# Block products with other sums in three PSUM banks, attention placed between the feed-forward products, and operands turned by DMA

**Trace summary.** One profiled execution on the slowest core, in us unless ns is written; L12 is line 12 of the kernel. 1 busy time (PEld: TensorE's weight loads), 2 busy tenths in 40 slices (PEclk: granted clock), 3 DMA queues, 4 the chain that ended last, 5 costly groups with the idle time before them and its releaser, 6 DMA issues.

```text
span 2856.5 us, 38796 instructions; the slowest of 8 cores (2842.9 to 2856.5 us)
## 1 busy us (share of the span) xinstructions
PE 2607.4 (91%) x12579; PEld 1222.1 (43%) x12579; DVE 1873.8 (66%) x2596; ACT 1076.3 (38%) x1465; POOL 103.8 (4%) x178
## 2 busy tenths in 40 slices
PE   2999997999999999999718999979999999999997
PEld 1444454444444444444313444544444444444443
DVE  5555566577656766777745555675677567667777
ACT  3222264244354445442132222542443544354421
POOL 0000000000010001000000000000000100010000
PEclk9999966999999999999958999669999999999999
DMA  5222201422174237325862222014222642273257
GB/s 149 74 89 89 74 31 60 177 104 89 60 174 129 83 81 175 126 87 178 255 143 70 83 87 87 31 60 158 110 87 74 155 140 89 80 178 126 87 188 242
DMA packets 74497, 325.59 MB, mean 114 GB/s; under 512 B 5625, under 2 KB 38448, under 8 KB 42560
## 3 DMA queue, kind: packets, MB, share of 16 engines
q0 software_dynamic: 24384, 172.11, 20.3%
q1 hardware_dynamic: 48640, 142.62, 15.2%
q10 hardware_dynamic: 1280, 8.39, 1.3%
HBM read 186.78 MB, written 67.11 MB: 89 GB/s over the span
## 4 chain that ended last, share of the span: by engine, by line
PE 85%; DVE 6%; DMA 4%; issue 3%; ACT 2%; SPq 0%; DVEq 0%; ACTq 0%; POOL 0%; POOLq 0%
PE p L500 41%; PE pb L500 39%; DMA st<-scr 2%; PE pb L612 1%; PE p L643 1%; PE pb L649 1%; PE p L624 1%; DVE bn L800 1%; PE p L641 1%; ACT xn_b L1032 1%; DMA raw<-wq 1%; DVE asum L859 1%; DMA xbuf<-x 1%; DVE xres L785 0%; DVE xres L783 0%
## 5 line engine op out<-in xcount | busy, mean ns | idle before, releaser
L500 PE MATMUL pb<-X,wdf 128*128 128x512 bf16 x2720 | 598.5, 379 | 1.1 <-ACT snap L950 1.0
L500 PE MATMUL p<-X,wdf 128*128 128x512 bf16 x2720 | 598.2, 379 | 0.0
L913 ACT ACTIVATE wc<-raw,zp_t 128x2048 bf16<-128x2048 bf16 (+1 forms) x136 | 264.6, 1946 | 372.3 <-PE pb L500 319.2
L500 PEld LDWEIGHTS pb<-X,wdf 128*128 128x128 bf16 x2720 | 266.0, 98 | 322.5 <-issue 2.1
L500 PEld LDWEIGHTS p<-X,wdf 128*128 128x128 bf16 x2720 | 266.1, 98 | 320.9 <-issue 0.2
L679 DVE TENSOR_TENSOR wdf<-raw 128x3072 bf16<-128x3072 bf16 (+1 forms) x200 | 344.2, 1721 | 37.5 <-DMA raw<-wd 20.6
L681 DVE TENSOR_TENSOR wdf<-raw 128x2048 bf16<-128x2048 bf16 (+1 forms) x200 | 239.6, 1198 | 0.0
L691 DVE TENSOR_TENSOR snap<-snap,snap 128x512 f32<-128x512 f32 x200 | 138.2, 691 | 142.2 <-ACT snap L954 142.2
L694 DVE TENSOR_TENSOR snap<-snap,snap 128x512 f32<-128x512 f32 x200 | 138.5, 693 | 128.9 <-ACT snap L958 122.1
L500 PE MATMUL pb<-act,wdf 128*128 128x512 bf16 x880 | 199.4, 383 | 15.0 <-DVE xres L783 13.0
L500 PE MATMUL p<-act,wdf 128*128 128x512 bf16 x880 | 195.6, 379 | 13.2 <-DVE xres L783 8.5
(11 more groups left out here) (157 smaller groups left out, 2930.2 us busy)
## 6 DMA issues: line engine op xcount, KB each, us to landing
raw<-wg POOLq DMA_DIRECT2D x44, 1024.0 KB, 5.3
raw<-wu POOLq DMA_DIRECT2D x44, 1024.0 KB, 5.1
scr<-st POOLq DMA_DIRECT2D x32, 1024.0 KB, 8.7
raw<-wd POOLq DMA_DIRECT2D x32, 896.0 KB, 7.6
raw<-wq SPq DMA_DIRECT2D x16, 1024.0 KB, 5.8
raw<-wk SPq DMA_DIRECT2D x16, 1024.0 KB, 5.3
raw<-wv SPq DMA_DIRECT2D x16, 1024.0 KB, 5.3
raw<-wo SPq DMA_DIRECT2D x16, 1024.0 KB, 5.6
```

The source lines that it names most:

```text
L500: ins = e.matmul(bank[un.u % 2], weights(un, k, j), operand(un, name, j), start=(first and j == 0), stop=(j == un.nj - 1), skip_group_chec ...
L913: e.activation(view(WC[u % 2], 0, [[n, 2], [1, n]]), view(RAW["ef"][u % 2], 0, [[3 * n, 2], [1, n]]), AF.Identity, bias=zp_t[:]).then_inc( ...
```

**Starting point.**

- median of 3 runs: 2866.6 us
- profiled execution, slowest core (core 0): 2856.5 us (cores: 2842.9 to 2856.5 us)
- TensorE busy: 2607.4 us, 91%
- VectorE busy: 1873.8 us, 66%
- ScalarE busy: 1076.3 us, 38%
- mean granted TensorE clock, core 0: 0.940
- HBM read, written: 186.78 MB, 67.11 MB

**Computes.**

```python
# x [2, 8192, 2048]; D = 2048, 16 heads of 128, HID = 5632
xn = layernorm(x)
q, k, v = (xn @ W.T).reshape(B, S, 16, 128)      # W = Wq, Wk, Wv; q and k get rope,
                                                 # which cancels inside one token; q's heads are permuted
probs = softmax(einsum('bshd,bstd->bsht', q, k) / sqrt(128))
attn  = einsum('bsht,bstd->bshd', probs, v).reshape(B, S, 2048) @ Wo.T
W8    = lambda wq, s: (wq - 128) * s[:, None]
ffn   = (silu(xn @ W8(wq_gate, s_gate).T) * (xn @ W8(wq_up, s_up).T)) @ W8(wq_down, s_down).T
out   = x + attn + ffn
```

**Change tried.** The seven products use other sums (Winograd's form): four sums of weight blocks instead of five, and results gathered in three PSUM banks a unit, with one copy out by ScalarE and five additions by VectorE. That leaves two of the eight banks for attention. Units are software-pipelined: the last four products of one unit stand between the first three of the next. Attention runs in 43 batches of 24 tokens in slots between the products of the first group's gate and up units; the mask is a minimum on VectorE after the exponential, and the row sum comes from a column of ones beside V. V is computed with tokens as rows (tokens stationary, weights moving), stored to DRAM and read back by head; the attention output is stored to DRAM and read back turned by DMA. The second chunk's layer norm runs between units of the first, and its rows are turned by DMA too. Residual and result meet in DRAM: x is copied to y there, and the result is added by DMA. Weights of the k, q and Wo units, and all 8-bit weights, are loaded on the sync queue.

```diff
--- before
+++ after
+B11, B22, B21, T1, T3, T2, T4 = range(7)
...
     for c in range(NCH):
+        for kind in ("v", "k", "q"):
+            for op in range(8):
+                unit(kind, c, op)
+        for j in range(8):
+            unit("gate", c, 0, 0, j)
+            unit("up", c, 0, 0, j)
+        unit("gate", c, 0, 1, 0)
         for op in range(8):
+            unit("fa", c, op, 0)
+        unit("up", c, 0, 1, 0)
+        unit("gate", c, 0, 1, 1)
+        unit("up", c, 0, 1, 1)
+        for op in range(8):
+            unit("wo", c, op)
+        for j in range(2, 7):
+            unit("gate", c, 0, 1, j)
+            unit("up", c, 0, 1, j)
+        unit("gate", c, 0, 2, 0)
+        for op in range(8):
+            unit("fa", c, op, 1)
+        unit("up", c, 0, 2, 0)
+        for j in range(1, 7):
+            unit("gate", c, 0, 2, j)
+            unit("up", c, 0, 2, j)
+        for op in range(8):
+            unit("fz", c, op, 2)
...
-    scr = nc.dram_tensor("scr", [NCH, 8, 128, 2048], F32).ap()
+    scr = nc.dram_tensor("scr", [NCH, 8, 4, 128, 512], F32).ap()
+    v_d = nc.dram_tensor("v_d", [NCH, CH, D], BF16).ap()
+    at_d = nc.dram_tensor("at_d", [NCH, CH, D], BF16).ap()
+    xn_d = nc.dram_tensor("xn_d", [CH, D], BF16).ap()
...
+        def turn_attention(c, tb, k, name):
+            o = AOFF[name] * 512
+            e.dma_start_transpose(view(AO, o, [[512, 8], [1, 512]]),
+                                  at_d[c, tb * 512:(tb + 1) * 512, k * 1024:(k + 1) * 1024]).then_inc(s_at[2 * tb + k], 16)
+        def turn_rows(tb, k, name):
+            e.dma_start_transpose(view(X7, name * 4096, [[512, 8], [1, 512]]),
+                                  xn_d[tb * 512:(tb + 1) * 512, k * 1024:(k + 1) * 1024]).then_inc(s_x7[2 * tb + k], 16)
...
+            for un in UNITS[c * PER + 8:(c + 1) * PER]:
+                if un.kind == "fa" and un.g == 0 and un.op == 5:
+                    e.wait_ge(p_av, NB * (c + 1))
+                    for k in range(3):
+                        e.wait_ge(s_o[k], 16 * len([t for t in range(NB * (c + 1)) if t % 3 == k]))
+                    turn_attention(c, 0, 0, B11)
+                    turn_attention(c, 1, 1, B22)
+                if un.kind == "wo" and un.op == 0:
+                    e.wait_ge(p_m3, the("fa", c, 7, 0).u + 1)
+                    turn_attention(c, 1, 0, T3)
+                    turn_attention(c, 0, 1, B21)
+                if un.kind == "fz" and un.op == 3 and c + 1 < NCH:
+                    e.wait_ge(p_m3, the("up", c, 0, 2, 6).u + 1)
+                    e.wait_ge(s_xn, 16 * 8)
+                    turn_rows(1, 0, T3)
+                    turn_rows(0, 0, B11)
+                    turn_rows(1, 1, B22)
+                    turn_rows(0, 1, B21)
+                    load_vw(0, 0)
+                    load_vw(0, 2)
+                load_w(un)
...
+        def load_vt(c, b):
+            t = NB * c + b
+            n = len(groups(b))
+            g = 3 * b
+            src = v_d[c].rearrange("(g i) (h d) -> (i h) g d", i=8, d=128)[:, g:g + n, :]
+            e.dma_start(view(VT, t % 4 * 480, [[160, n], [1, 128]]), src).then_inc(s_vt[t % 4], 16)
+        def store_o(c, b):
+            t = NB * c + b
+            n = len(groups(b))
+            g = 3 * b
+            e.wait_ge(a_o, t + 1)
+            dst = at_d[c].rearrange("(g i) (h d) -> (i h) g d", i=8, d=128)[:, g:g + n, :]
+            e.dma_start(dst, OB[t % 3][:, 0:n * 128].rearrange("p (g d) -> p g d", d=128)).then_inc(s_o[t % 3], 16)
...
+        def keep_partial(un, k):
+            if un.kind == "fa" and un.g == 0:
+                e.dma_start(scr[un.c, un.op, k], ST[k][:]).then_inc(s_st[k], 16)
             else:
+                e.dma_start(scr[un.c, un.op, k], ST[k][:], accum_op=ALU.add).then_inc(s_st[k], 16)
...
+            if u is not None and u.kind == "k":
+                r = u.c * CH + u.op * 128
+                e.dma_start(dy[r:r + 128, :], dx[r:r + 128, :]).then_inc(s_yc, 16)
...
+        def m7(un):
+            e.wait_ge(v_u2, un.u + 1)
+            if un.kind == "v":
+                e.wait_ge(v_w3, 2 * (set_of(un) + 1))
+            product(un, 7, BB[un.u % 2], False).then_inc(p_m7, 1)
+        def m2(un):
+            e.wait_ge(a_snap, un.u + 1)
+            if un.kind == "v":
+                e.wait_ge(s_vw[un.op // 4][1], 16 * (un.c + 1))
+            else:
+                wait_c1(e, un)
+            product(un, 2, BA[un.u % 2], False).then_inc(p_m2, 1)
+        def m4(un):
+            e.wait_ge(v_u3, un.u + 1)
+            product(un, 4, BB[un.u % 2], False).then_inc(p_m4, 1)
+        def m3(un):
+            e.wait_ge(v_c22, un.u + 1)
+            if un.kind == "v":
+                e.wait_ge(v_w4, 2 * (set_of(un) + 1))
+            else:
+                e.wait_ge(v_s4, un.r + 1)
+            product(un, 3, BD[un.u % 2], False).then_inc(p_m3, 1)
...
+        def scores(c, b):
+            t = NB * c + b
+            if b == 0:
+                last = the("q", c, 7)
+                e.wait_ge(a_q, 24 * (c + 1))
+                e.wait_ge(v_c12, last.u + 1)
+                if c == 0:
+                    e.wait_ge(a_scl, 3)
+                else:
+                    e.wait_ge(a_y, 16 * c)
+            if t > 0:
+                e.wait_ge(a_exp, t)
+            for k, g in enumerate(groups(b)):
+                ins = e.matmul(PE_[:, k * 128:(k + 1) * 128], Kb[:, g * 128:(g + 1) * 128],
+                               Qb[:, g * 128:(g + 1) * 128], start=True, stop=True, skip_group_check=True)
+            ins.then_inc(p_sc, 1)
+        def times_v(c, b):
+            t = NB * c + b
+            e.wait_ge(v_pm, t + 1)
+            e.wait_ge(s_vt[t % 4], 16 * (t // 4 + 1))
+            if t > 0:
+                e.wait_ge(a_o, t)
+            for k, g in enumerate(groups(b)):
+                ins = e.matmul(PF_[:, k * 129:(k + 1) * 129], PB[t % 6][:, k * 128:(k + 1) * 128],
+                               VT[:, t % 4 * 480 + k * 160:t % 4 * 480 + k * 160 + 129],
+                               start=True, stop=True, skip_group_check=True)
+            ins.then_inc(p_av, 1)
...
+            between(p, 0)
             if w is not None:
+                m7(w)
+            between(p, 1)
+            if u is not None:
+                m1(u)
+            between(p, 2)
+            if w is not None:
+                m2(w)
+            between(p, 3)
+            if u is not None:
+                m6(u)
+            between(p, 4)
+            if w is not None:
+                m4(w)
+            between(p, 5)
+            if u is not None:
+                m5(u)
+            if w is not None:
+                m3(w)
...
+        def s23(un):
+            n = un.nj * 128
+            wait_c0(e, un)
+            e.wait_ge(v_s1, un.r + 1)
+            if un.prev is not None:
+                e.wait_ge(p_m6, un.prev.u + 1)
+            a = c_off(un, 2)
+            e.tensor_tensor(view(WR, a, [[s_off(un, 1) - a, 2], [1, n]]), view(WR, a, [[s_off(un, 0) - a, 2], [1, n]]),
+                            view(WR, c_off(un, 0), [[0, 2], [1, n]]), ALU.subtract).then_inc(v_s23, 1)
+        def s4(un):
+            n = un.nj * 128
+            wait_c1(e, un)
+            e.wait_ge(v_s23, un.r + 1)
+            if un.prev is not None:
+                e.wait_ge(p_m3, un.prev.u + 1)
+            o = s_off(un, 2)
+            e.tensor_tensor(WR[:, o:o + n], WR[:, c_off(un, 1):c_off(un, 1) + n],
+                            WR[:, s_off(un, 1):s_off(un, 1) + n], ALU.subtract).then_inc(v_s4, 1)
...
+        def attn_sums(c, q):
+            if q == 0:
+                for k in range(4):
+                    e.wait_ge(s_at[k], 16 * (c + 1))
+            def part(name):
+                o = AOFF[name] * 512 + q * 2048
+                return AO[:, o:o + 2048]
+            n = 8 * c + 4 * q
+            e.tensor_tensor(part(T1), part(T3), part(B11), ALU.subtract).then_inc(v_at, 1)
+            e.wait_ge(v_at, n + 1)
+            e.tensor_tensor(part(T3), part(T3), part(B22), ALU.subtract).then_inc(v_at, 1)
+            e.tensor_tensor(part(T2), part(B22), part(T1), ALU.subtract).then_inc(v_at, 1)
+            e.wait_ge(v_at, n + 3)
+            e.tensor_tensor(part(T4), part(B21), part(T2), ALU.subtract).then_inc(v_at, 1)
...
+        def get_u2(un):
+            s = un.u % 2
+            e.wait_ge(p_m6, un.u + 1)
+            e.wait_ge(a_snap, un.u + 1)
+            e.tensor_tensor(U2S[s][:], M1S[s][:], BB[s][:], ALU.add).then_inc(v_u2, 1)
+        def get_u3(un):
+            s = un.u % 2
+            e.wait_ge(p_m7, un.u + 1)
+            e.tensor_tensor(U3S[:], M1S[s][:], BB[s][:], ALU.add).then_inc(v_u3, 1)
+        def get_c22(un):
+            e.wait_ge(p_m5, un.u + 1)
+            e.wait_ge(v_u3, un.u + 1)
+            take(un, 3, U3S[:], BD[un.u % 2][:])
+        def get_c21(un):
+            e.wait_ge(p_m4, un.u + 1)
+            take(un, 2, M1S[un.u % 2][:], BB[un.u % 2][:])
+        def get_c12(un):
```

(283 more changed lines are left out.)

1501 lines of the change are left out of this document (699 added, 802 removed).

**Forecast.** TensorE was taken as the bound: floor 2415 us, plus short matmuls 71, start 40 and 15, end 20, boundaries 20, attention stalls 32, turned loads 20, together 2633 us; predicted 2635 us, range 2570 to 2740 us.

**Effect.** The edit cost 6.7% of the run time.

| | median | range of the undisturbed runs | ratio to the kernel before |
|---|---|---|---|
| kernel before | 2869.6 us | | |
| changed kernel | 3062.4 us | 3050.0 to 3071.0 us | 1.067, 95% interval 1.064 to 1.071 |

The change makes the kernel 6.7% slower, where 8% faster was forecast. The profiled execution of the changed kernel has a span of 3052.8 us on its slowest core.

The account below looks back on a forecast made before the run.

Parts of the forecast that it names:

- The step that failed: Attention units: 11 us of ScalarE work against 12.3 us of products, 1 us of stalls in each of 32 units, 32 us.
- The floor: TensorE's product matmuls over the whole kernel: 10,976 at 220 ns each, 2415 us, unchanged by the change.
- The start: Kernel start: about 40 us until the first products, 15 us more because layer norm paces the first four units.
- its term for short matmuls: On TensorE, some 900 short matmuls and transposes that remain, at 79 ns each, 71 us.
- chunk boundary: Boundaries between groups and chunks, 20 us.
- end: The end of the kernel, 20 us.
- The way in which the time could end on the other side: Turned loads ten times a plain 5.8 us, holding up weight loads: about 2930 us; slower by over 0.3% given 0.06.

**Why the prediction was wrong.**

**The main cause.** The kernel became 6.7% slower because the attention was put between the products with its steps on VectorE and ScalarE in the wrong place in their queues. The V product of a batch needs the bank that ScalarE's scaled copy of the batch before must empty, and that copy needs VectorE's reciprocal. The reciprocal stood behind an addition that waits for the product just begun, so the chain (reciprocal 0.17 us, copy 0.88 us, and other work queued before them, 3.0 us in the case shown) began only when that product had ended, and TensorE, which had nothing between, waited. The same happened to the exponential, which stood behind a copy, an output or a centring of weights. With these steps moved ahead of the waiting instruction, and nearly nothing else changed, the kernel took 2809 us instead of 3062, and turned from 6.7% slower to 2.1% faster than before. With the attention as one piece, and no product between its batches, it took 2877 us, about as long as the kernel before.

**What such a stall costs.** Of the 187.5 us that the first chunk's attention window takes beyond its products, 119 us are waits and some 14 us attention's own short matmuls. The remaining 55 us are mostly products at a lower clock: the window's granted clock is 0.84. Eight matmuls of a product take 1.89 us in the timeline where the clock is full. After a gap of 2.92 us they take 3.28:

```profile
620.14 0.33 PE L841 MATMUL pe<-Qb,Kb 128*128 128x128 bf16 x3 [2.92 <-ACT p_b L1360]
...
620.46 3.28 PE L685 MATMUL pa<-X,wr 128*128 128x512 bf16 x8
```

They run for most of that time at the lower of the two levels, 1.2 instead of 2.4 GHz. This does not follow each gap at once: the product right behind the gap of 3.01 us at 605.7 still took 1.89 us, and it was after one more gap, of 2.06 us, that 16 matmuls took 5.30 us instead of 3.62. With the queues in order the granted clock in the window is 0.95, and the same count gives 30 us of waits and 15 us for the clock. So in these windows a gap on TensorE is paid about one and a half times: once idle, and half again in the products behind it.

**The step that failed.** The forecast took the attention units by their sums: 11 us of ScalarE's work for 12.3 us of products, so 1 us of stalls a unit, 32 us in all. The sum was somewhat low. In the first window ScalarE was busy for 170 us, which is 12.1 us for each unit's 56 product matmuls, and these are worth 12.0 us; 27 us of it are 21 table loads that the forecast did not have. But that is not what cost the time, since with the steps moved ahead nearly the same 166 us of ScalarE's work fit in 228 us instead of 356. A sum of busy times is a bound only where the steps may move against each other. Here each slot has a deadline, the end of one product of 1.7 us, and what counts is what stands ahead of the step in its own queue. Beyond their products the 32 units took 378 us, of which 241 us were waits; with the 32 us and some 40 us for the attention's short matmuls the forecast had 72. That is 306 us of the miss of 427 us (3062 against 2635). The forecast named the single bank each for scores and outputs beside its 32 us of stalls, and gave no working for them: it did not walk one slot through the queues.

**The other terms.** The floor had the right count, 10,976 product matmuls, and a price slightly too high: at 214.6 ns rather than 220 they are 2355 us, 60 us less than forecast. The start was mis-sized. At 192.0 us TensorE had done 472 product matmuls, worth 101 us, so the start cost 91 us (9 of them transposes, which the forecast had in its term for short matmuls), where 55 were forecast; the kernel before had paid 80 us for its layer norm and then ran almost without a gap (293.7 busy of 295 us). The first product starts at 27 us instead of 80, of which 18.4 us are the wait for the first normalised rows, and later ones wait for rows and their sums (16.1, 8.7 and 7.0 us are the largest entries). Not forecast at all were the six copies of x into y, issued within 3 us because nothing in their queue waited: two gaps of 31 and 25 us. With each copy made to wait for the first product of its own unit, the kernel took 3006 and 3014 us, about 50 us less. Another 50 us were left in that run as 48 waits of 6 us at most for the sums of weight blocks, of which the kernel before had less than 1 us; why these sums come late was not tested. Together these give back what hiding the second layer norm saved (81 us before): with the attention left out the changed kernel takes 2684 us, and the kernel before, less its 197 us of attention, 2673. How the rest divides between chunk boundary, end and small waits was not tested.

**The way in which the time could end on the other side.** The forecast put it on the turned loads, at ten times a plain load of 1 MB, with the weight loads held up behind them. Their medians to landing are 9.1 us (attention's) and 10.5 us (the rows'), where a plain one took 5.8, and VectorE waited 5.5 us for those of attention. The holding up was seen too, though small: the four turned loads of the second chunk's rows took the sync queue for 24.7 us from 1446.0 on. The next 8-bit weights were issued behind them at 1472, ScalarE waited 21.1 us for these, and TensorE 10.2 us. What part of this the turned loads alone cost was not tested. The outcome was on the slower side, but for another reason, and the 0.06 given to it was too little for a change that ties four engines together slot by slot.

**ScalarE's function tables.** They were the strongest rival as a cause. 50 loads of 1.28 us come with the switches between the exponential and the gate units' Silu. With Silu in the exponential's place, which leaves 7 of them, the kernel takes 2984 to 3022 us, some 60 us less than 3062, and still 4.6% more than before. A part of the cost, then, and not the cause.

**What to carry to other kernels.**

When work of another stage is put between products, walk one slot through every in-order queue: for each small step that TensorE will wait for, look at what stands ahead of it, and move it in front of any instruction that waits for a product issued later. Busy shares say nothing on this; a window in which no engine is full, and whose waits all name short instructions, is its mark. A large copy outside the critical path is worth a wait of its own as well: here six of them, with nothing to wait for, were issued all at once, and the weight loads issued meanwhile landed some 30 us late.

**What was unexpected of the hardware.**

- The clock's lower level came back after gaps of only 2 to 3 us within dense work: 16 matmuls took 5.30 us instead of 3.62 behind gaps of 3.01 and 2.06 us, and 8 took 3.28 instead of 1.89 behind one of 2.92. The granted clock of the attention window was 0.84 with 119 us of waits in 356, and 0.95 with 30 us in 228.
- Six copies of 1 MB within DRAM, issued together, took a median of 27.6 us to land, and weight loads issued meanwhile on another queue took 35.1 and 37.3 us instead of 4.7 and 3.6.
- Writing k and q with one bf16 element every 32 bytes costs 2.3 us for 128x512; the kernel before wrote runs of 8 elements in 0.69 us. The rows have the mean of a group in the changed kernel:

```profile
L1072 DVE TENSOR_TENSOR Kb<-u,pd 128x512 bf16<-128x512 f32 x32 | 74.9, 2341 | 20.7 <-PE pd L685 19.1
...
L1311 ACT ACTIVATE Kb<-pa 128x512 bf16<-128x512 f32 x16 | 37.9, 2369 | 17.2 <-PE pa L685 17.2
```

  The Trainium skill gives a rule for this in "SBUF — State Buffer", section "Door 1: The DMA port swizzle (why `[64,N]` ≈ `[32,N]`)": SBUF has lines of 16 bytes, and an access pays for each new line. The trace agrees in kind, with 3.4 times the duration when each element lies in its own line. It hardly set the time here: from 250 to 400 us, in the k and q units, TensorE is busy without a gap beside it, and the first scores of the two chunks wait 5.9 us together for the last write of q.
